# V formed transposed beside the key tile and turned back through the turn bank; the third x prepared before the loop

### Which function is being tuned?

```python
qkv = x @ w_qkv.T                      # 512 q + 128 k + 128 v columns
q, k, v = split(qkv); q, k = rope(q), rope(k)
scores = q @ k.T * 16**-0.5            # causal, 4 query heads per k/v head
attn = softmax(scores) @ v
x = layernorm(x + attn @ w_o.T)
gate = softmax(x @ W_gate.T); thr = sigmoid(x @ W_thr + b_thr) * 0.125
w = relu(gate - thr); w = w / sum(w)
moe = sum_e w[e] * (x @ A_w[e].T) @ B_w[e].T * 2
x = layernorm(x + x @ W_base.T + b_base + moe)
```

### What does the change do?

V is formed in the key tile's bank with the weight as the stationary operand, rows being features, in two quarters of 6 matmuls with 256 columns. ScalarE copies the result to a buffer (vT_of), TensorE turns its two 128x128 tiles into the turn bank, and ScalarE copies them from there to v_one. Of the second sequence three quarters instead of two are formed before the loop. The third x goes to x_tok, right behind the first loads; ScalarE copies it after the first V, and VectorE instead of GpSimd takes its low part, both before the loop. The fourth x is loaded and split two steps earlier. VectorE's read of the output bank moves from the end of a step to before the step's third maximum. PLAN and some orders within a step move with it.

```diff
 PLAN = {
-    0: "q12.2 |", 1: "q12.3 |", 2: "q20.0 | q20.1", 3: "q20.2 q20.3 | q21.0", 4: "q21.1 | q21.2 q21.3", 5: "q22.0 | q22.1",
-    6: "q22.2 | q22.3", 7: "q30.0 |", 8: "q30.1 | q30.2", 9: "q30.3 | q31.0", 10: "q31.1 | q31.2", 11: "q31.3 w00.0 | w00.1",
+    0: "q12.3 |", 1: "v00 q20.0 | q20.1", 2: "q20.2 |", 3: "v10 q20.3 | q21.0", 4: "q21.1 | q21.2", 5: "q21.3 | q22.0",
+    6: "q22.1 | q22.2", 7: "q22.3 | q30.0", 8: "q30.1 |", 9: "v20 q30.2 q30.3 | q31.0", 10: "q31.1 | q31.2", 11: "q31.3 w00.0 | w00.1",
...
-    18: "a00.0 y01 | a00.1", 19: "a00.2 a00.3 | w10.0", 20: "w10.1 | w10.2", 21: "w11.0 w11.1 | w11.2",
+    18: "a00.0 y01 | a00.1", 19: "a00.2 a00.3 | w10.0", 20: "w10.1 | w10.2", 21: "w11.0 w11.1 v30 | w11.2",
...
-X_HIGH_STEP, X_LOW_STEP = 4, 5
+X_HIGH_STEP, X_LOW_STEP = 2, 3
...
+        third_x = x_tok[:, :, :].rearrange("p t d -> p (t d)").rearrange("p (k s) -> p k s", k=KC)
...
+        def vT_of(b):
+            return swapped[:, S:2 * S] if b else prob[:, 0, 0:S]
...  SyncE
+            sp.wait_ge(raw_lo, first_chunks)
+            sp.dma_start(third_x, xT[2]).then_inc(third_in, 16)
             fill_first((0,), (0,))
...
-            load_xT(2)
...
-                if j == 2:
+                if j == 0:
                     load_xT(3)
...  TensorE
-                        for k in range(KC):
-                            c = slice((q - 2) * P, (q - 1) * P)
-                            last = three(value_bank(b)[:, S + (q - 2) * P:S + (q - 1) * P], x_hi[:, k, c], x_lo[:, k, c],
-                                         wq_hi[:, k, QK:QKV], wq_lo[:, k, QK:QKV], k == 0, k == KC - 1)
+                        for k in (2 * (q - 2), 2 * (q - 2) + 1):
+                            last = three(value_bank(b)[:, S:2 * S], wq_hi[:, k, QK:QKV], wq_lo[:, k, QK:QKV],
+                                         x_hi[:, k, :], x_lo[:, k, :], k == 0, k == KC - 1)
...
+                if kind == "value":
+                    take(task, TURN, turn_full, turn_free)
+                    pe.wait_ge(vT_done, b + 1)
+                    for i in range(NT):
+                        last = pe.transpose(turn_ps[:, i * P:(i + 1) * P], vT_of(b)[:, i * P:(i + 1) * P], ident[:, :])
+                    last.then_inc(turn_full, 1)
...
-            for q in range(2):
+            for q in range(3):
                 dense_quarter(("qkv", 1, 2), q)
...  ScalarE
             def value_copy(b):
                 act.wait_ge(acc_full, nth(("qkv", b, 2), ACC) + 1)
+                act.activation(vT_of(b), value_bank(b)[:, S:2 * S], ACT.Copy).then_inc(vT_done, 1)
+            def value_turned(b):
+                act.wait_ge(turn_full, nth(("value", b, 0), TURN) + 1)
...
                 act.activation(v_one[:, b % V_RING, :, :, 0:DH].rearrange("p t g d -> p (t g) d"),
-                               acc[:, S:2 * S].rearrange("p (n d) -> p n d", d=DH), ACT.Copy).then_inc(v_step, 1)
+                               turn_ps[:, 0:NT * P].rearrange("p (n d) -> p n d", d=DH), ACT.Copy).then_inc(turn_free, 1)
...
             qkv(1, 0)
             value_copy(0)
+            x_high(2)
...
-                if j == 0:
-                    x_high(2)
...  VectorE
+            def read_values(n):
                 dve.wait_ge(pv_done, 2 * n + 2)
                 dve.transpose(o_turn[:, :, :, :].rearrange("p o k c -> p (o k c)"), o_ps[:, :]).then_inc(o_read, 1)
+            def normalize(n):
...
             rotate_add(3)
+            x_low(2)
...
+                if first and 0 <= j - LAG_PV and (j - LAG_PV) % 2:
+                    read_values((j - LAG_PV) // 2)
...
                 if first:
                     maximum(j, 2)
...  GpSimd
-                if j == 1:
-                    x_low(2)
```

More of the change, by code:

```diff
@@ L62 @@
 EVACUATED = {0: HEAD[1:]}
-SPLIT_STEP = {(1, 0): 0, (1, 1): 1, (1, 2): 2, (2, 0): 6, (2, 1): 7, (2, 2): 8, (3, 0): 14, (3, 1): 15, (3, 2): 18}
+SPLIT_STEP = {(1, 0): 0, (1, 1): 1, (1, 2): 2, (2, 0): 6, (2, 1): 8, (2, 2): 9, (3, 0): 14, (3, 1): 15, (3, 2): 19}
 FILL_STEP = {1: 3, 2: 11, 3: 20}
 CHUNK_STEP = (2, 3, 4, 5, 6, 7, 8, 9, 10, 12)
-X_HIGH_STEP, X_LOW_STEP = 4, 5
-KINDS = {"q": "qkv", "w": "wo", "y": "yT", "a": "adapt", "f": "ffn", "h": "hT", "m": "moe"}
+X_HIGH_STEP, X_LOW_STEP = 2, 3
+KINDS = {"q": "qkv", "w": "wo", "y": "yT", "a": "adapt", "f": "ffn", "h": "hT", "m": "moe", "v": "value"}
 X_TOK_STEP = (11, 17, 25, 33)
@@ L149, in build @@
         first_in = [sem(f"first_in{i}") for i in range(4)]
-        xT_in, x_in, small_in, tab_in = sem("xT_in"), sem("x_in"), sem("small_in"), sem("tab_in")
+        xT_in, third_in, x_in, small_in, tab_in = sem("xT_in"), sem("third_in"), sem("x_in"), sem("small_in"), sem("tab_in")
         xT_hi_done, xT_lo_done = sem("xT_hi_done"), sem("xT_lo_done")
@@ L155, in build @@
         swap_done, rope_done, rest_done = sem("swap_done"), sem("rope_done"), sem("rest_done")
-        v_step = sem("v_step")
+        vT_done = sem("vT_done")
         k_full = sem("k_full")
@@ L183, in build @@
         LN, EVAC = ("wo", "ffn"), ("qkv", "wo", "ffn")
-        ACC, TURN = ("qkv", "wo", "adapt", "ffn"), ("max", "yT", "hT")
+        ACC, TURN = ("qkv", "wo", "adapt", "ffn"), ("max", "yT", "hT", "value")
         def pieces(j, late):
@@ L291, in load_xT @@
                 if b:
-                    sp.wait_ge(xT_lo_done, b)
+                    sp.wait_ge(xT_lo_done, min(b, 2))
                 sp.dma_start(xT_raw[:, :, :], xT[b]).then_inc(xT_in, 16)
@@ L354, in _ @@
                             sp.wait_ge(acc_free, nth(("wo", b - 1, 1), EVAC) + 1)
+                        else:
+                            sp.wait_ge(xT_lo_done, 3)
                         sp.dma_start(x_tok[:, :, :], x[b]).then_inc(x_in, 16)
@@ L498, in scores_t @@
                 if u == 0 and n == 1:
-                    pe.wait_ge(v_step, 1)
+                    pe.wait_ge(vT_done, 1)
                 use = 3 * u + n
@@ L517, in values @@
                 if g == 0:
-                    pe.wait_ge(v_step, b + 1)
+                    pe.wait_ge(turn_free, nth(("value", b, 0), TURN) + 1)
                 if u == 0:
@@ L614, in x_high @@
             def x_high(b):
-                act.wait_ge(xT_in, 16 * (b + 1))
                 if b == 2:
+                    act.wait_ge(third_in, 16)
                     act.wait_ge(acc_full, nth(("qkv", 0, 2), ACC) + 1)
-                act.activation(x_home[b][0], xT_raw[:, :, :], ACT.Copy).then_inc(xT_hi_done, 1)
+                else:
+                    act.wait_ge(xT_in, 16 * min(b + 1, 3))
+                act.activation(x_home[b][0], third_x if b == 2 else xT_raw[:, :, :], ACT.Copy).then_inc(xT_hi_done, 1)
             def value_copy(b):
-                acc = value_bank(b)
                 act.wait_ge(acc_full, nth(("qkv", b, 2), ACC) + 1)
+                act.activation(vT_of(b), value_bank(b)[:, S:2 * S], ACT.Copy).then_inc(vT_done, 1)
+            def value_turned(b):
+                act.wait_ge(turn_full, nth(("value", b, 0), TURN) + 1)
                 if b >= V_RING:
@@ L640, in qkv @@
                     act.wait_ge(rope_done, n)
+                if i == 0 and b >= 2:
+                    act.wait_ge(turn_full, nth(("value", b - 1, 0), TURN) + 1)
                 w = 2 * S if i < 2 else S
@@ L701, in turn @@
                     h_turned(task)
+                if task[0] == "value":
+                    value_turned(task[1])
             def gate(b):
@@ L763, in _ @@
                     exps(j - LAG_ST, 1)
-                for task in dense_of(j - 2):
-                    layer_norm(task)
+                if j < UNITS:
+                    for task in dense_of(j - 2):
+                        layer_norm(task)
                 if second:
                     exps(j - LAG_ST, 2)
+                if j >= UNITS:
+                    for task in dense_of(j - 2):
+                        layer_norm(task)
                 for task in turns(j, False):
                     turn(task)
+                for b in range(1, B):
+                    for i in range(3):
+                        if SPLIT_STEP[b, i] == j - 1:
+                            split_second(b, i)
                 for kind, b, t in evacuated(j):
@@ L774, in _ @@
                         adapt((kind, b, t))
-                if j == 0:
-                    x_high(2)
                 if j < STEPS - 1 and 0 <= j - LAG_PV - 1 and (j - LAG_PV - 1) % 2:
                     attn_high((j - LAG_PV - 1) // 2)
[L779 to L782, removed]
+                for n in chunk_step:
+                    if chunk_step[n] == j:
+                        high(n)
                 for b in range(1, B):
@@ L791, in _ @@
                     attn_high((j - LAG_PV) // 2)
-                for n in chunk_step:
-                    if chunk_step[n] == j:
-                        high(n)
                 if j == X_HIGH_STEP:
@@ L831, in x_low @@
                 dve.wait_ge(xT_hi_done, b + 1)
```

(27 more changed lines are left out.)

### What does the profiler show before the change?

The page is one execution under the profiler, slowest core; times in us unless marked ns, Lnnn a source line. Parts: engine busy times, 40 slices in busy tenths (PEclk is TensorE's granted clock), DMA queues, the critical chain, the costliest instruction groups (busy, mean ns, idle before and its releaser), DMA issues.

```text
span 234.6 us, 5043 instructions
## 1 busy us (share of the span) xinstructions
PE 212.3 (90%) x1930; PEld 161.0 (69%) x1930; DVE 172.9 (74%) x355; ACT 120.9 (52%) x237; POOL 121.6 (52%) x182
## 2 busy tenths in 40 slices
PE   6999977999899999999699989999998997988990
PEld 6999967977577655687576656776665575766760
DVE  7796574679988888987748797987879655383764
ACT  4676244684967384566455333565533554414321
POOL 5000269498698666676853244574334377333312
PEclk9999997999999999999999999999999999799998
DMA  6907904762130845002003900211000031100103
GB/s 212 327 24 197 286 10 137 204 178 96 45 97 1 234 91 153 1 11 84 3 3 87 239 17 12 81 44 50 3 3 1 1 92 46 45 3 0 44 23 111
DMA packets 14823, 19.35 MB, mean 82 GB/s; under 512 B 2512, under 2 KB 8144, under 8 KB 14800
## 3 DMA queue, kind: packets, MB, share of 16 engines
q1 hardware_dynamic: 14224, 18.71, 27.3%
q10 hardware_dynamic: 576, 0.33, 0.5%
HBM read 8.93 MB, written 2.10 MB: 47 GB/s over the span
## 4 chain that ended last, share of the span: by engine, by line
PE 57%; DVE 20%; POOL 8%; issue 7%; ACT 6%; POOLq 0%; DVEq 0%; ACTq 0%
PE acc L388 9%; PE o_ps L527 8%; PE acc L390 7%; PE acc L389 7%; PE score L482 6%; DVE neg_max L868 4%; PE score L485 4%; PE st L507 3%; DVE o_turn L885 3%; PE score L571 2%; PE st L505 2%; DVE stats L927 2%; DVE raw L921 1%; DVE o_turn L889 1%; DVE roped_cos L853 1%
## 5 line engine op out<-in xcount | busy, mean ns | idle before, releaser
L868 DVE TENSOR_REDUCE neg_max<-score 128x2 f32<-128x512 f32 (+1 forms) x96 | 62.6, 678 | 26.1 <-PE score L485 25.8
L654 ACT ACTIVATE prob<-st 128x512 f32<-128x512 f32 x96 | 53.6, 593 | 39.2 <-PE st L507 37.1
L1196 POOL TENSOR_SCALAR_AFFINE_SELECT prob<-prob 128x512 f32<-128x512 f32 x64 | 42.4, 668 | 43.4 <-ACT prob L654 42.8
L482 PE MATMUL score<-k_aug,q_aug 96*128 96x128 bf16 (+1 forms) x256 | 44.7, 251 | 1.4 <-DVE neg_max L868 1.2
L485 PE MATMUL score<-mask_b,ident_b 128*128 128x128 bf16 x256 | 42.4, 222 | 0.0
L482 PEld LDWEIGHTS score<-k_aug,q_aug 96*128 96x128 bf16 x256 | 25.4, 99 | 11.0 <-DVE neg_max L868 4.0
L527 PE MATMUL o_ps<-prob,v_one 128*32 128x128 f32 (+1 forms) x512 | 27.4, 331 | 2.1 <-DVE o_turn L885 1.8
L485 PEld LDWEIGHTS score<-mask_b,ident_b 128*128 128x128 bf16 x256 | 25.5, 99 | 3.4
L527 PEld LDWEIGHTS o_ps<-prob,v_one 128*32 128x32 f32 x512 | 14.0, 109 | 16.4 <-issue 10.7
L507 PE MATMUL st<-q_aug,k_aug 98*128 98x512 bf16 x64 | 19.5, 385 | 1.4 <-ACT prob L654 1.4
L1166 POOL TENSOR_TENSOR swapped<-swapped,tables 128x512 f32<-128x512 f32 (+1 forms) x8 | 8.6, 1075 | 17.3 <-ACT swapped L644 17.3
(11 more groups left out here) (240 smaller groups left out, 555.4 us busy)
## 6 DMA issues: line engine op xcount, KB each, us to landing
q_aug<-part SPq DMA_DIRECT2D x21, 256.0 KB, 3.4
xT_raw<-in_xT SPq DMA_DIRECT2D x4, 512.0 KB, 4.3
x_tok<-in_x SPq DMA_DIRECT2D x4, 512.0 KB, 3.6
k_aug<-part SPq DMA_DIRECT2D x21, 64.0 KB, 3.1
raw<-in_wo SPq DMA_DIRECT2D x4, 256.0 KB, 5.6
raw<-in_wb SPq DMA_DIRECT2D x4, 256.0 KB, 3.5
out<-raw SPq DMA_DIRECT2D x4, 256.0 KB, 2.1
q_aug<-part SPq DMA_DIRECT2D x6, 128.0 KB, 2.4
```

What stands on the lines that cost most here:

```text
L482: pe.matmul(score[use % 2][:, i * width:(i + 1) * width], q[0:ROWS, R * g + r, t * P:(t + 1) * P], k[0:ROWS, g, 0:width], start=True, stop ...
L654: act.activation(prob[:, i, n * 512:(n + 1) * 512], st[use % 2][:, :], ACT.Exp, scale=SCALE).then_inc(exp_done, 1)
L868: dve.tensor_reduce(neg_max[:, n % 2, at:at + heads, t], score[use % 2][:, :].rearrange("p (h k) -> p h k", h=heads), AX.X, ALU.max, negat ...
L1196: pool.affine_select(out=v, in_=v, compare_op=ALU.is_ge, fill=0.0, base=0, pattern=[[0, R], [1, P]], channel_multiplier=-1).then_inc(maske ...
```

### What were the times without the change?

| what | value |
|---|---|
| median of three runs | 237.39 us |
| profiled execution: its time, its span | 237.03 us, 234.6 us |
| mean granted TensorE clock | 0.981 |
| TensorE busy in the span | 212.3 us (90%) |
| VectorE, ScalarE, GpSimd busy | 172.9, 120.9, 121.6 us |
| VectorE busy from 50 to 75 us | 21.71 of 25 us |
| GpSimd busy from 50 to 75 us | 21.08 of 25 us |
| chain that ended last, by engine | PE 57%, DVE 20%, POOL 8%, ACT 6% |
| TensorE idle, released by ScalarE's exponential, at the first form of the transposed scores (L505) | 3.4 us in 4 waits |
| TensorE idle, released by VectorE's read of the output bank (L885) | 1.8 us in 5 waits |
| TensorE warm-up ahead of the loop (L581) | 50 matmuls, 24.71 to 27.68 us |
| first scores matmul | 27.51 us |

### What did the forecast say?

The prediction took the loop to be bound by TensorE, busy 90% of the span. Its terms summed to 7.4 us less, giving 230.0 us; with 2 us given back it forecast 232.0 us, range 228.8 to 236.0.

### Faster or slower?

The kernel now needs 4.9% less time.

The changed kernel took 225.62 us (median of four runs, 224.87 to 228.95); the kernel before 237.44 us. The ratio is 0.951 (95% interval 0.946 to 0.957): 11.8 us less. Executions of one kernel differ mainly by how long they ran at half clock; where the slowest of them shifts a difference of two medians, the difference is also given without the executions more than 1.5% above the kernel's fastest.

What follows compares the result with a forecast made beforehand.

Steps and rivals of the forecast that it cites:

- The third x removes a wait of 1.9 us and 1.7 us of half clock: Third x split before the loop: TensorE's 1.9 us wait and 1.7 us of lowered clock behind it go, 3.6 us less.
- The early read takes part of 1.8 us of waits: VectorE's earlier read of the output bank takes part of 1.8 us of TensorE waits; 0.5 us counted.
- V saves 3.3 us in the loop: Loop, all four sequences: fewer, wider V matmuls, less the added turns, take about 3.3 us less.
- The spacing: V matmuls on TensorE: one with 128 columns or 256 starts 0.12 us after the one before it.
- The prologue counts nothing: Before the loop: 1.4 us shorter, a quarter (0.7 us) longer; scores behind it wait for transfers, so nothing counted.
- 2 us given back: Taken off the summed gain: VectorE takes over the low part, ScalarE copies V twice, exponential waits may grow; 2 us.
- The strongest way to the other side: Loop: VectorE and ScalarE set the pace, front gain gone by step 12; about 1 us wait at each turn, 240 us.

### Why the time fell by more than predicted

The forecast was 232.0 us, and 225.6 us were measured. The main cause of the gain is that TensorE waits less for the other engines, and not that work was taken off it: with V formed as before and all else changed the kernel took 226.6 us, so 10.9 of the 11.8 us do not need V's new form. The largest part comes from two orders on ScalarE (the last split of the fourth sequence's q and k one step later; in the last steps the third exponential ahead of the layer norm). In the kernel before, these two alone lowered the time from 239.5 to 233.0 us (5.1 us without its slowest executions); put back in the changed kernel they cost 6.1 us (5.7 us likewise). The third x split before the loop is worth 3.2 us by the trace, the early read of the output bank 2.7 to 2.9 us. V's new form, which gives the change its name, is worth 1.3 us with the rest in place; what it would be worth alone in the kernel before was not tried.

Point by point:
- *The third x removes a wait of 1.9 us and 1.7 us of half clock, 3.6 us.* Right within 0.4 us. Alone in the kernel before it put the loop 3.2 us ahead, and the stretch behind the wait, which ran at clocks of 0.79 and 0.54, ran at 1.00. These are products with 256 columns in that stretch of the kernel before (start, duration):

```profile
38.29 0.41 PE L389 MATMUL acc<-xT_lo,wq_hi 128*128 128x256 f32 x1
38.51 0.41 PE L390 MATMUL acc<-xT_hi,wq_lo 128*128 128x256 f32 x1
```

  The Trainium skill, TensorE: Matmul & The Clock Gate, section What's actually happening, has two clock levels, 2.4 GHz and 1.2 GHz; this case agrees, as 256-column products that started 0.12 us apart elsewhere started 0.21 to 0.22 us apart there.
- *The early read takes part of 1.8 us of waits; 0.5 us counted.* This term was mis-sized. With the read alone put back, the kernel took 2.7 us more: TensorE waited 3.4 us for the bank and 1.5 instead of 0.4 us for the residual additions that come after it on VectorE, and 1.4 us less for the maxima. The 1.8 us were read as a ceiling. They were none here: with the rest of the change in, the same late read held TensorE up for longer, and also what stands behind it on VectorE.
- *V saves 3.3 us in the loop.* Wrong. The spacing was read rightly: 24 narrow products became 12 wide ones at nearly the same distance, and two turns took 0.14 to 0.22 us and not 0.42. But with V put back, and the wait for the wb chunk out of the way in both kernels, the loop took only 0.4 us longer. At least in part the saving turned into waits: 4.5 us against 3.4 us for the maxima, and 0.6 us for a transfer. The assumption that failed is that TensorE alone sets the loop's pace.
- *The prologue counts nothing.* This held against the kernel before, whose first maximum started at 28.2 us; in three profiles of kernels with the new prologue it started at 27.7, 27.8 and 28.3 us. With V in the old form and the extra quarter kept it started at 29.2 us. So the new form paid for the quarter that moved ahead of the loop, which is 1.0 of its 1.3 us.
- *2 us given back, as VectorE has more to do and the waits for the exponential may grow.* The sum had no term for two reorderings that stood in the diff, and whose waits, 2.0 and 1.4 us, stood in the profile of before as TensorE idle until ScalarE's exponential. This is the step that cost the prediction most, 5 to 6 us: these waits went and took stretches of half clock with them. One new wait for the exponential did arise, 2.7 to 3.1 us at 54 us, because TensorE now comes to these exponentials before a wb chunk, whose copy stands ahead of them on ScalarE, has landed; with these chunks one step later the kernel took 224.6 us, 0.7 to 1.0 us less.
- *The strongest way to the other side: ScalarE and VectorE, in fixed order, set the pace, the front gain is waited away by step 12, and late turns bring the time to 240 us.* The first half came true. The changed kernel was 6.0 and 6.4 us ahead at step 6 in its two profiles and 0.2 and 2.0 us ahead at step 12, through the wait at 54 us and the half clock behind it. With the wb chunks one step later it was 5.3 us ahead at step 12. The second half did not come true: TensorE waited at none of V's four turns, and from step 12 on the second profile gained another 7.4 us, where the two orders and the early read act.

The parts add up roughly, by the times: 3.5 us for the third x, 5.7 for the orders, 2.9 for the read, 1.3 for V, less 0.7 for the new wait, is 12.7 us against 11.8. The parts were measured around two different kernels, and half clock differs by execution. The other moves, among them the fourth x two steps earlier, the second sequence's extra quarter before the loop and other orders within a step, were not tried by themselves.

### What carries over to other kernels?

Read every reordering in a diff against the list of waits, also when it looks like housekeeping: here two reordered pieces of work on an engine that was busy 52% of the time were worth 5 to 6 us, and the rebuilt product on the engine that was busy 90% was worth 1.3 us. A wait seen before a change need not bound what its cause costs after it (1.8 us before, 3.4 us with the rest of the change in). When work is taken off the busiest engine, ask which engine's fixed order it then meets, and which transfer, harmless before, now ends the wait.

### What did the runs show of the hardware?

A product with 128 columns and an f32 stationary operand takes about as long as one with 256: the first start 0.11 us apart, the second 0.12 us, while bf16 products with 128 columns start 0.06 us apart:

```profile
27.51 0.22 PE L482 MATMUL score<-k_aug,q_aug 96*128 96x128 bf16 x1
27.57 0.22 PE L485 MATMUL score<-mask_b,ident_b 128*128 128x128 bf16 x1
```

The weight load of an f32 product, in the timeline of the kernel before:

```profile
17.30 0.19 PEld L390 LDWEIGHTS st<-wq_hi,xT_lo 128*128 128x128 f32 x1
```

and that of a bf16 product, in the same timeline:

```profile
27.51 0.10 PEld L485 LDWEIGHTS score<-mask_b,ident_b 128*128 128x128 bf16 x1
```

The f32 load lasts 0.19 us against 0.10 us. The Trainium skill, TensorE: Matmul & The Clock Gate, section Weight-path perf modes — Fast Weight Load (FWL) and DoubleRow, says that the fast load of 128 weights is on for types other than FP32; this trace agrees. That the load is what holds the narrow products apart is argued from these rows, not shown.

A wait of 1.4 to 3.1 us on TensorE was mostly followed by a stretch at half clock, and its length differed between executions. In the changed kernel, behind the same wait at 54 us, the mean clock from 53 to 65 us was 0.72 in one execution and 0.86 in another, which is 3.4 against 1.7 us lost. Behind a wait of 2.0 us that ended between 114 and 117 us in three kernels there was no half clock in the kernel before, a clock of 0.69 over 11.0 us with the third x alone changed, and of 0.63 over 14.0 us in the changed kernel with the two orders put back. So this wait cost its 2.0 us and 0, 3.4 or 5.2 us on top. The kernel before ranged over 6.5 us in one comparison of seven runs; with the two orders alone changed its four runs lay within 1.1 us.
